# Expert weights of the first layer loaded behind the scatter, awaited by quarters, and two reorderings of VectorE's combinations

**Profiler page.** How to read it: one execution, slowest core, us unless ns; L and a number is a source line. 1 busy time by engine, 2 the same in 40 slices (tenths; PEclk the granted TensorE clock), 3 DMA queues, 4 the chain that set the end, 5 groups by cost and what they waited for, 6 DMA issues and landing times.

```text
span 1148.5 us, 22421 instructions
## 1 busy us (share of the span) xinstructions
PE 1101.5 (96%) x6584; PEld 948.4 (83%) x6584; DVE 798.4 (70%) x2139; ACT 640.1 (56%) x1737; POOL 542.3 (47%) x540
## 2 busy tenths in 40 slices
PE   8979998899999999999999999999999989899996
PEld 6767876688998989889899899898898977677874
DVE  6658868766766767667667666666766776568856
ACT  4247753465656556656555656564755655257740
POOL 1536648165337336427436535543633520546643
PEclk9989999999999999999999999999999999899998
DMA  9976566100200200200110010020010007925545
GB/s 355 415 298 206 185 206 198 55 1 1 93 2 1 92 0 0 76 16 0 37 55 0 32 59 0 0 91 0 0 37 1 1 29 288 365 91 182 185 164 184
DMA packets 38622, 114.85 MB, mean 100 GB/s; under 512 B 4384, under 2 KB 4384, under 8 KB 36512
## 3 DMA queue, kind: packets, MB, share of 16 engines
q1 hardware_dynamic: 33440, 97.30, 23.5%
q0 software_dynamic: 5120, 16.78, 4.3%
HBM read 79.20 MB, written 34.87 MB: 99 GB/s over the span
## 4 chain that ended last, share of the span: by engine, by line
PE 83%; DVE 6%; ACT 4%; issue 3%; DMA 2%; another core or an unknown queue 1%; POOL 1%; DVEq 0%; SPq 0%; ACTq 0%; POOLq 0%
PE bank L1610 22%; PE bank L1649 13%; PE bank L1741 8%; PE bank L1682 8%; PE bank L1585 7%; PE bank L1623 6%; PE bank L1499 5%; PE bank L1596 4%; PE bank L1546 2%; PE bank L1518 2%; DMA xn<-x_rows 2%; PE bank L1737 1%; PE bank L1678 1%; DVE x L1209 1%
## 5 line engine op out<-in xcount | busy, mean ns | idle before, releaser
L611 POOL TENSOR_TENSOR scores<-scores,pinv 128x512 f32<-128x512 f32 (+3 forms) x256 | 180.2, 734 | 205.4 <-DVE pinv L1317 205.4
L1216 DVE TENSOR_TENSOR pT_lo<-bank,pT_hi 128x512 fp32r<-128x512 f32 (+2 forms) x192 | 100.9, 553 | 92.7 <-ACT pT_hi L849 92.5
L554 POOL TENSOR_TENSOR tback_lo<-experts,tback_hi 128x768 fp32r<-128x768 f32 x62 | 114.2, 1843 | 84.6 <-ACT tback_hi L756 84.6
L878 ACT ACTIVATE scores<-scores,nmax 128x512 f32<-128x512 f32 (+3 forms) x256 | 140.6, 561 | 0.0
L1281 DVE CUSTOM_DVE_ANT_0 scores<-bank,causal 128x512 f32<-128x512 f32 (+3 forms) x256 | 112.2, 485 | 1.4 <-issue 0.4
L849 ACT ACTIVATE pT_hi<-bank 128x512 fp32r<-128x512 f32 (+2 forms) x192 | 87.0, 489 | 41.6 <-PE bank L1623 41.5
L1610 PE MATMUL bank<-xnT_hi,wqs_hi 128*128 128x512 f32 x256 | 102.7, 401 | 0.6 <-DVE vv_lo L1220 0.6
L1610 PE MATMUL bank<-xnT_lo,wqs_hi 128*128 128x512 f32 x256 | 101.3, 396 | 0.0
L1610 PE MATMUL bank<-xnT_hi,wqs_lo 128*128 128x512 f32 x256 | 101.2, 395 | 0.0
L1623 PE MATMUL bank<-ident,scores 128*128 128x128 f32 x640 | 90.9, 273 | 2.7 <-DVE pT_lo L1216 2.4
L1623 PEld LDWEIGHTS bank<-ident,scores 128*128 128x128 f32 x640 | 75.5, 141 | 11.8 <-DVE pT_lo L1216 2.6
(11 more groups left out here) (242 smaller groups left out, 3508.2 us busy)
## 6 DMA issues: line engine op xcount, KB each, us to landing
experts<-in_ffn_w SPq DMA_DIRECT2D x32, 768.0 KB
xn<-x_rows SPq DMA_DIRECT2D x62, 256.0 KB, 2.8
y_rows<-xn SPq DMA_DIRECT2D x62, 256.0 KB, 2.0
raw_q<-in_wq SPq DMA_DIRECT2D x8, 1024.0 KB
raw_d<-in_wd SPq DMA_DIRECT2D x8, 1024.0 KB
x_rows<-experts SPq DMA_DIRECT2D x1, 7936.0 KB, 29.9
raw_w<-in_ffn_w SPq DMA_DIRECT2D x8, 768.0 KB, 5.3
raw_kv<-in_wkv SPq DMA_DIRECT2D x8, 512.0 KB, 3.3
```

The costliest lines, as they stand in the source:

```text
L554: nc.gpsimd.tensor_tensor(tback[par][1][:], experts[:, bass.ds(at + FRONT, GU - FRONT)], tback[par][0][:].bitcast(F32), ALU.subtract).then ...
L611: nc.gpsimd.tensor_tensor(s, s, pinv[k % 2][:, i:i + 1].to_broadcast([P, P * (i + 1)]), ALU.mult).then_inc(att.normed, 1)
L878: nc.scalar.activation(s, s, ACT.Exp, bias=nmax[par][:, i:i + 1], scale=-1.0, accum_out=psumr[par][:, i:i + 1]).then_inc(att.exp, 1)
L1216: nc.vector.tensor_tensor(pT[1][:, lo_col:hi_col], bank[b][:, 0:hi_col - lo_col], pT[0][:, lo_col:hi_col].bitcast(F32), ALU.subtract).then ...
```

**Timings so far.**

| what | value |
|---|---|
| median of 3 runs | 1151.86 us (1150.12 to 1153.79) |
| the profiled execution | 1150.28 us, span 1148.5 us |
| busy: TensorE, VectorE, ScalarE, GpSimd | 96%, 70%, 56%, 47% |
| chain that ended last | TensorE 83%, VectorE 6%, ScalarE 4%, issue 3%, DMA 2% |
| DMA moved | 114.85 MB, 100 GB/s over the span |

**Computes.**

```python
def _moe_forward(x, gate_w, w_gate_up, w_down, shared_w_gate_up, shared_w_down):
    x2 = x.reshape(-1, 512)                                  # 1024 tokens
    g_s, u_s = jnp.split(x2 @ shared_w_gate_up.T, 2, axis=-1)   # shared: 512 inner
    shared_out = jax.nn.silu(g_s) * u_s @ shared_w_down.T
    probs = jax.nn.softmax(x2 @ gate_w.T, axis=-1)           # 16 experts
    topk_vals, topk_idx = jax.lax.top_k(probs, 2)
    topk_vals = topk_vals / jnp.sum(topk_vals, axis=-1, keepdims=True)
    combine = jnp.sum(jax.nn.one_hot(topk_idx, 16) * topk_vals[..., None], axis=1)
    gu = jnp.einsum('th,eih->eti', x2, w_gate_up)            # 128 inner
    g, u = jnp.split(gu, 2, axis=-1)
    out_e = jnp.einsum('eti,ehi->eth', jax.nn.silu(g) * u, w_down)
    return jnp.einsum('eth,te->th', out_e, combine) + shared_out

x = x + 0.5 * ffn(layernorm(x))
x = x + attention(layernorm(x))     # causal, 32 heads, 8 key-value heads, 2 x 512 tokens
x = x + 0.5 * ffn(layernorm(x))
```

**Change tried.** In the first layer SyncE issues four experts ahead of the scatter and twelve behind it, in groups between the first tiles' loads and stores; ahead of the third and the fourth quarter it waits until the one before has landed. In the second layer all sixteen are still issued ahead of the scatter, but a quarter at a time, each once the one before has landed. ScalarE waits for a tile's weights by quarters instead of halves, up to tile 9. VectorE does the multiplication of slot 6 between the two halves of the first combination. At the end, the last four additions of the shared result are split in two pairs with a combination between them.

```diff
--- before.py
+++ after.py
@@ -1,3 +1,4 @@
+import itertools
 from contextlib import ExitStack
 from collections import namedtuple
 
@@ -29,12 +30,13 @@
 
 TILES = (2 * TOK + NEXP * (P - 1)) // P
 WORDS = TILES // 4 + 1
-EARLY_TILES = 7
-LOADED_HALF = NEXP // 2 * 16
+EARLY_TILES = 9
+QUARTER = NEXP // 4
+LOADED_QUARTER = QUARTER * 16
+LOADED_ALL = NEXP * 16
 ROUNDED = 12582912.0
 DOWN_ORDER = (0, 1, 2, 3, 4, 6, 5, 7)
 DOWN_AT = {s: DOWN_ORDER.index(s) for s in DOWN_ORDER}
-EARLY = (1, 8)
 RING = 4
 GU = HC * 2 * INTER
 FRONT = 2 * INTER
@@ -272,7 +274,9 @@
             at = [(word >> 4 * k & NEXP - 1) * FW for k in range(RING + 2)]
             if not loads:
                 return at, None
-            return at, [((word >> 4 * k + 3 & 1) + 1) * LOADED_HALF for k in range(RING + 2)]
+            quarter = LOADED_QUARTER * (QUARTER - 1)
+            early = [(word >> 4 * (k - 1) if k else word << 4) & quarter for k in range(RING + 2)]
+            return at, [e + LOADED_QUARTER for e in early]
 
         def tile_steps(step):
 
@@ -434,39 +438,50 @@
                 def load_expert(e):
                     sp.dma_start(experts[:, e * FW:(e + 1) * FW], ffn_w[e]).then_inc(moe[n].weights, 16)
 
-                for e in range(NEXP // 2):
-
-                    if n == 0 and e == 4:
-                        load_shared(n, 2)
-                    load_expert(e)
+                def quarters_there(count):
+
+                    sp.wait_ge(moe[n].weights, count * LOADED_QUARTER)
+
+                def load_quarter(q):
+                    for e in range(QUARTER * q, QUARTER * q + QUARTER):
+                        load_expert(e)
+
+                load_quarter(0)
                 if n == 1:
-                    load_shared(n, 2)
-
-                sp.wait_ge(moe[n].weights, LOADED_HALF)
-                if n == 0:
-
-                    sp.wait_ge(once.cleared, 16)
-                for e in range(NEXP // 2, NEXP // 2 + EARLY[n]):
-                    load_expert(e)
+                    quarters_there(1)
+                    load_quarter(1)
+                load_shared(n, 2)
+                if n == 1:
+                    for q in (2, 3):
+                        quarters_there(q)
+                        load_quarter(q)
+
 
                 sp.wait_ge(route[n].scattered, 2 * TT * 16)
                 for k in range(4):
                     load_tile(n, 0, k)
-
-
-                left = range(NEXP // 2 + EARLY[n], NEXP)
-                for e in left[:1]:
-                    load_expert(e)
+                later = iter(range(QUARTER, NEXP) if n == 0 else ())
+
+                def load_later(count):
+                    for e in itertools.islice(later, count):
+                        load_expert(e)
+
+                if n == 0:
+                    quarters_there(1)
+                load_later(1)
                 load_tile(n, 1, 0)
-                for e in left[1:3]:
-                    load_expert(e)
+                load_later(2)
                 load_tile(n, 1, 1)
-                for e in left[3:]:
-                    load_expert(e)
+                load_later(1)
                 for k in range(4):
                     store_tile(n, 0, k)
                     if k < 2:
                         load_tile(n, 1, k + 2)
+                    if k % 2 == 0 and n == 0:
+                        if k == 0:
+                            sp.wait_ge(once.cleared, 16)
+                        quarters_there(2 + k // 2)
+                    load_later(2)
                 with sp.Fori(2, TILES // 4) as it:
                     for k in range(4):
                         load_tile(n, it, k)
@@ -760,7 +775,7 @@
                     nonlocal at, there
                     j, par = 4 * it + k, k % 2
                     if j <= TILES - 2:
-                        back(1 - par, at[k + 2], there[k + 2] if n == 0 and j < EARLY_TILES else 2 * LOADED_HALF)
+                        back(1 - par, at[k + 2], there[k + 2] if n == 0 and j < EARLY_TILES else LOADED_ALL)
                     if j <= TILES - 2:
                         turned(1 - par, j + 2)
                     if j >= 1:
@@ -779,7 +794,7 @@
 
                 act.wait_ge(route[n].table, 1)
                 at, there = places(act, 0, loads=True)
-                back(0, at[1], there[1] if n == 0 else 2 * LOADED_HALF)
+                back(0, at[1], there[1] if n == 0 else LOADED_ALL)
 
                 act.wait_ge(ffn[n].dn_lo, BEFORE // 2)
                 front(at[1])
@@ -1113,10 +1128,10 @@
                 nc.vector.tensor_tensor(w[1][:], raw_w[e % 2][:, GU:FW], w[0][:].bitcast(F32),
                                         ALU.subtract).then_inc(ffn[n].dn_lo, 1)
 
-            def add_down(n, s):
+            def add_down(n, s, tiles=range(HALF)):
 
                 f = ffn[n]
-                for t in range(HALF):
+                for t in tiles:
                     tile = HALF * (s % 2) + t
                     dve.wait_ge(f.d_mm, HALF * DOWN_AT[s] + t + 1)
                     if s < BEFORE:
@@ -1196,9 +1211,9 @@
                 dve.wait_ge(route[n].scattered, 2 * TT * 16)
                 tile_steps(step)
 
-            def combine(n, t):
-
-                for m in range(2):
+            def combine(n, t, parts=(0, 1)):
+
+                for m in parts:
                     for tile in (t, t + 1):
                         if m == 0:
                             dve.wait_ge(gathered[tile], 2 * 16 * (n + 1))
@@ -1395,8 +1410,9 @@
                 low_gu(n, NSH - 1)
                 low(n, BEFORE + 1)
                 low_dn(n, NSH - 1)
-                combine(n, 0)
+                combine(n, 0, (0,))
                 multiply(n, SLOTS - 2)
+                combine(n, 0, (1,))
                 low(n, SLOTS - 2)
                 combine(n, 2)
                 add_down(n, SLOTS - 2)
@@ -1414,8 +1430,9 @@
             multiply(1, SLOTS - 1)
             low(1, SLOTS - 1)
             combine(1, 4)
+            add_down(1, SLOTS - 1, range(0, HALF // 2))
             combine(1, 6)
-            add_down(1, SLOTS - 1)
+            add_down(1, SLOTS - 1, range(HALF // 2, HALF))
 
 
         @block.tensor
```

**Effect.** Run time went up by 1.1%.

The kernel after takes 1164.93 us (median of 7 runs, 1161.77 to 1166.42) against 1152.28 us before (8 runs, 1150.12 to 1154.22). The ratio is 1.0111, 95% interval 1.0096 to 1.0126: 12.65 us slower, above the range of 1143 to 1156 us, where 1.5 us faster was forecast.

The account below looks back on a forecast made before the run. TensorE was taken to bound the kernel nearly everywhere, DMA the first layer's start. First layer 0 gained, 1.5 us lost; second layer 2 us and reorderings 1 us gained: net about 1.5 us faster, 1150.3 us, range 1143 to 1156.

Parts of the forecast that it names:

- a head start of 8 us: First layer, first tiles: five experts fewer ahead of the scatter save TensorE 6.77 us standing and some 1.6 us slow clock.
- the bytes that return: First layer, scatter to tile 8: 12.8 MB take 31.5 us at 408 GB/s, plus about 4 us; idle some 8 us.
- The scatter's early end: First layer: the scatter, then paced by its issues, the last at 56.90, should be ready near 60 us.
- tile 8 near 96 us: First layer: tile 8's load lands near 96 us; before the change its transposes ran at 96.18 us.
- Loads late by more than their bytes and a second layer that gains nothing, for 1156 us: Strongest way to the other side: first layer's tile 8 comes 4 us later still, second layer gains nothing; 1156 us.
- The clock: First layer: some 1.6 us of slow clock regained at the first tiles, about 1.5 us lost before tile 8.
- The second layer and the reorderings: Second layer's 4.24 us stand: 2 us gain from waiting by quarters; combination reorderings: 1 us allowed for both.

**Why the prediction was wrong.**

**Main cause.** The kernel is 12.65 us slower because SyncE now issues twelve experts' weights (768 KB each) behind the scatter, the last four directly ahead of the load of tile 8, in one queue. TensorE stood 12.76 us for that tile. With the first layer's loads changed alone the kernel took 1163.49 us against 1150.01 us for the kernel before; the kernel after with these loads put back took 1148.70 us. Where the same bytes came behind the scatter in another order, about two thirds of the loss went by the medians, and more by the ratios: with four more tile loads ahead of the last experts 1155.41 us against 1150.94 us (ratio 1.0014, 0.9983 to 1.0045), with eight experts sent at once ahead of tile 4's load 1155.28 us against 1150.98 us (1.0034, 1.0011 to 1.0057).

**The step that failed first: a head start of 8 us.** The prediction said that with five experts fewer ahead of the scatter TensorE would lose a stand of 6.77 us and 1.6 us of slow clock, so that the first tile started 8 us sooner. It started 0.4 us sooner (71.51 against 71.92 us). The experts' transfers were taken for what held ScalarE. They weren't: ScalarE's gate of slot 3 (its Silu of the fourth shared slot) ran 3.4 us after the start of GpSimd's last scatter issue before the change (60.32 and 56.90 us), with a DMA share of 1.03 from 46 to 59 us, and 3.6 us after it in the kernel after (59.96 and 56.34 us), with a share of 0.57. With 8 of the 16 scatters left out, the last issue was at 45.96 us, the gate ran at 48.78 us, TensorE's stand was gone, and the first tile came at 61.12 us; whether the issues or their bytes did it, that run does not tell. The trace had a hint ahead of the change, in the second layer: there ScalarE's gate of slot 3 ran at 1002.93 us and the last of GpSimd's 16 issues was at 999.28 us, 3.65 us apart again:

```profile
999.28 0.97 POOL L582 DMA_INDIRECT x_rows<-xn,rows  x1 [0.30 <-issue]
...
1002.93 0.60 ACT L720 ACTIVATE sg<-bank 128x512 f32<-128x512 f32 x1 [3.70 <-remote]
```

The equal distance points to the scatter, but alone it would not have cleared the transfers, as the DMA share there was 0.87 from 990 to 1003 us. By itself a missing head start would have cost nothing against the kernel before, as the sum gave it all back ahead of tile 8. It turned into a loss through the order of SyncE's issues, told under the bytes that return.

**The scatter's early end: right, but worth little.** It was taken to be ready near 60 us, and SyncE issued the first tile loads at 59.09 us, against 64.05 us before. Tile 0 was not waiting for it; TensorE reached tile 0's transposes only at 71.51 us.

**The bytes that return: right in kind, and the term that failed by size, tile 8 near 96 us.** The sum had 12.8 MB (twelve experts, nine tile loads and four stores) flow from 60 us on at 408 GB/s, with 4 us more for issues and one drained queue, a term for which it gave no row, and tile 8 land near 96 us, for a stand of about 8 us that merely used up the head start. But SyncE works in program order, and its second expert stands behind tile 4's load, which waits for tile 0's transposes. So the DMA engines were empty from 68 to 72 us (0 GB/s), the last eight experts were issued behind the stores of the first results, from 82.49 to 97.67 us, with a stand of 7.8 us for the third quarter among them, and tile 8 landed at 107.3 us. Before, the last expert had been issued by 76.80 us. The lateness of the first tile is thus handed on to the end of the stream. In the execution with half of the scatter, where the head start was there (10.4 us), tile 8 came at 98.44 us with a stand of 12.42 us, and the kernel took 1152.35 us in its one execution: the gain is given back there, much as the prediction had it.

The Trainium skill, in "DMA: Bandwidth & Descriptors", section "Queues, rings and completion order", states that each DMA engine takes the descriptors of a ring in order. The trace agrees: tile 8's load, issued behind four experts, took 9.25 us where the median of the kernel's tile loads is 2.8 us. Without SyncE's wait for the third quarter it was issued 4 us sooner, behind eight experts, took 12.6 us and arrived at nearly the same time.

**Loads late by more than their bytes and a second layer that gains nothing, for 1156 us: named, but too small.** The prediction's strongest way to the other side had tile 8 come 4 us later than 96 us. Its transposes ran at 107.34 us, 11 us after the 96.18 us of the kernel before. With half of the scatter, where the head start was there, they ran only 2.3 us late (98.44 us), so most of the 11 us is the missing head start handed on by SyncE's order.

**The clock: the loss right, the gain not.** In the 12.76 us stand the granted clock fell to 0.50 and was 0.53 from 107 to 111 us, and tiles 8 and 9 lay 4.42 us apart instead of 2.84, 1.6 us for the restart, where 1.5 was forecast. Of the two levels that the Trainium skill gives in "TensorE: Matmul & The Clock Gate", Part 1, 1.2 and 2.4 GHz, 0.50 of full speed is the lower one, and the row agrees. The 1.6 us that the first tiles should have got back did not come, since TensorE still stood 4.43 us ahead of them and had a granted clock of 0.64 from 62 to 68 us (0.60 before).

**The second layer and the reorderings: 3 us allowed, neither found nor excluded.** The stand of 4.24 us at the second layer's shared matmuls became one of 3.43 and one of 1.86 us (0.23 before). With the first layer's loads put back, all the rest of the change measured 1148.70 us against 1150.01 us, ratio 0.998 (0.9954 to 1.0006), no difference that can be told; a gain of 3 us lies within that interval.

**What to carry to other kernels.**

Moving bytes out of a stretch helps only if they were what ended the wait there: compare the end of the wait with the end of each suspect in a second place where the same code runs, best one where only one of the suspects is present. When bulk loads and small urgent loads share one queue, count what is issued ahead of the first small load that is needed soon, and from what event on it is issued; a bulk load whose issue waits for progress of the pipeline inherits every lateness of it. Here the same bytes behind the scatter cost 1.1% in one order and 0.1 to 0.3% (0.4% by the medians) in two others.

**What the runs showed of the hardware that was not expected.**

While GpSimd issues a run of indirect DMAs (16, one every 1.28 us), ScalarE stood for releases that the trace puts down to no engine ("remote"), though TensorE's matmuls of that slot stand earlier in the timeline. It went on 2.6 to 3.7 us after the start of the last issue: 3.42 us before the change, 3.62 after it, 2.55 with the first layer's loads alone, 3.43 without the third quarter's wait, 3.33 with the tile loads moved ahead, 3.58 with eight experts at once, 3.17 with the first layer put back; in the second layer 3.65 us before and 3.58 after. With half of the issues, and half of their bytes, the stand was gone. VectorE saw it too: in the kernel after its addition at 52.10 us started behind 1.77 us of the same kind. What is held up on the way from TensorE to ScalarE and VectorE, or whether TensorE itself ran later than its modelled ends say, these runs do not settle.
